# First chunks of x and of the projections rounded on chip, zero products ahead of the first tile

**Profiler page.** The page is one execution under the profiler, slowest core; times in us unless marked ns, Lnnn a source line. Parts: engine busy times, 40 slices in busy tenths (PEclk is TensorE's granted clock), DMA queues, the critical chain, the costliest instruction groups (busy, mean ns, idle before and its releaser), DMA issues.

```text
span 611.7 us, 9119 instructions; the slowest of 8 cores (606.7 to 611.7 us)
## 1 busy us (share of the span) xinstructions
PE 587.8 (96%) x2680; PEld 263.6 (43%) x2680; DVE 423.0 (69%) x689; ACT 201.2 (33%) x374; POOL 378.7 (62%) x341
## 2 busy tenths in 40 slices
PE   3799999999999999999999999999999999999995
PEld 1244444444444444444444444444444444444442
DVE  1369323577779777768777777777777769876775
ACT  0234934447842322232233223322320014400243
POOL 9200899400082197999999989989515495614950
PEclk9888999999999999999999999999999999999999
DMA  8999461599930101423423413324423739874433
GB/s 100 157 168 229 164 233 34 168 302 289 247 79 2 69 3 68 153 66 110 158 62 110 150 49 130 104 95 153 149 104 115 263 137 316 318 264 137 173 138 138
DMA packets 45105, 90.25 MB, mean 148 GB/s; under 512 B 19328, under 2 KB 26496, under 8 KB 41728
## 3 DMA queue, kind: packets, MB, share of 16 engines
q1 hardware_dynamic: 36464, 58.47, 29.6%
q0 software_dynamic: 8448, 30.94, 20.0%
q10 hardware_dynamic: 144, 0.26, 0.1%
HBM read 60.82 MB, written 23.59 MB: 138 GB/s over the span
## 4 chain that ended last, share of the span: by engine, by line
PE 93%; DMA 3%; DVE 1%; issue 1%; POOL 1%; ACT 1%; DVEq 0%; ACTq 0%; POOLq 0%
PE P L580 46%; PE P L871 24%; PE P L315 9%; PE P L467 9%; PE P L349 5%; DMA proj<-projT 3%; PE P L382 1%; POOL xf L80 0%; POOL proj L80 0%; ACT hact L617 0%; PE P L282 0%; PE P L284 0%; DVE hact L633 0%; ACT junk L766 0%; DVE xsum L204 0%
## 5 line engine op out<-in xcount | busy, mean ns | idle before, releaser
L580 PE MATMUL P<-x1t,ring 128*128 128x512 bf16 x768 | 181.6, 379 | 2.6 <-DVE ebuf L599 1.4
L204 POOL TENSOR_TENSOR ring<-ring 128x512 bf16<-128x512 bf16 x120 | 135.1, 1159 | 12.9 <-DMA ring<-wgu 9.5
L580 PE MATMUL P<-xsum,ring 128*128 128x512 bf16 x576 | 140.0, 379 | 0.0
L580 PEld LDWEIGHTS P<-x1t,ring 128*128 128x128 bf16 x768 | 75.0, 98 | 93.6 <-issue 3.9
L204 POOL TENSOR_TENSOR stage<-stage 128x512 bf16<-128x512 bf16 x60 | 68.0, 1169 | 45.5 <-DMA stage<-wd 43.6
L580 PEld LDWEIGHTS P<-xsum,ring 128*128 128x128 bf16 x576 | 56.4, 98 | 68.0 <-issue 0.4
L871 PE MATMUL P<-tbuf,hact 128*128 128x512 bf16 x384 | 83.7, 379 | 0.0
L315 PE MATMUL P<-xf,proj 128*128 128x512 bf16 x256 | 64.9, 418 | 14.0 <-DMA proj<-projT 14.0
L871 PE MATMUL P<-tbuf,sbuf 128*128 128x512 bf16 x288 | 62.8, 379 | 0.0
L595 ACT ACTIVATE ebuf<-P 128x512 f32<-128x512 f32 x48 | 28.2, 588 | 101.0 <-PE P L580 101.0
L617 ACT ACTIVATE hact<-P 128x512 bf16<-128x512 f32 x48 | 28.6, 597 | 93.6 <-PE P L580 65.3
(11 more groups left out here) (89 smaller groups left out, 673.4 us busy)
## 6 DMA issues: line engine op xcount, KB each, us to landing
tbuf<-t_hbm SPq DMA_DIRECT2D x14, 1536.0 KB, 7.3
ring<-wgu POOLq DMA_DIRECT2D x12, 1024.0 KB, 5.3
xtok_sb<-xtok SPq DMA_DIRECT2D x16, 512.0 KB, 5.3
t_hbm<-stage SPq DMA_DIRECT2D x8, 896.0 KB, 4.6
stage<-wd POOLq DMA_DIRECT2D x12, 512.0 KB, 3.6
xf<-xfm POOLq DMA_DIRECT2D x16, 256.0 KB, 25.1
x_hbm<-x1k SPq DMA_DIRECT2D x16, 256.0 KB, 4.0
xres<-x_hbm SPq DMA_DIRECT2D x16, 256.0 KB, 6.7
```

What stands on the lines that cost most here:

```text
L204: out[o] = (p.mark(eng, lambda e: e.tensor_tensor(d, a, b, op), *toks, *behind),)
L580: fn = lambda e, dk=dk, lhsT=lhsT, rhs=rhs: e.matmul(bank(b), lhsT, rhs, start=(start and dk == 0), stop=(stop and dk == 3), skip_group_ch ...
```

**Timings so far.**

| | before |
|---|---|
| time, median of 3 | 614.08 us |
| profiled execution, its own time | 613.22 us |
| its span on the slowest core (core 6) | 611.7 us |
| spans of the eight cores | 606.7 to 611.7 us |
| mean granted clock of the cores | 0.988 to 0.997 |
| TensorE busy on core 6 | 587.8 us (96%) |
| VectorE / ScalarE / GpSimd busy | 423.0 / 201.2 / 378.7 us |

**Reference program.**

```python
ab = xis; AB = exp(xis)
def rfs(v):                                   # v: rows of 1024
    dot = v @ (ab[:, None] * proj_matrix).T   # 1024 random features
    corr = 0.5 * sum(v * v, -1)[..., None] * (ab * ab)
    return 1 / 32 * AB * exp(dot - corr)
attn = rfs(x) @ rfs(input_weights).T
x = layernorm(x + attn)
gate, up = x @ w_gate.T / 127, x @ w_up.T / 127      # hidden 3072
x = layernorm(x + (silu(gate) * up) @ w_down.T / 127)
```

**Change tried.** The first chunk of x and the first chunk of the projections are copied by SyncE's queue as float32 into a tile `raw` (it lies where features of tile 0 are written later). VectorE rounds one into `xf`, ScalarE the other into `proj`. GpSimd's queue starts with the second pair. The load of `xisc` stands behind the two copies in SyncE's queue, the first exponential of ScalarE behind its rounding. TensorE multiplies zeros (`junk`, the tile `mhalf` as weights, into bank 6, which is written anew later) ahead of steps 0, 2, 4 and 6 of the first unit: 8, 2, 4 and 9 products of 128x512.

```diff
--- before.py
+++ after.py
@@ -114,6 +114,7 @@
     iw = at("iw", 18, 8192, BF16)
     xf = at("xf", 34, NT * 4096, BF16)
     wt = at("wt", 66, 8192, BF16)
+    raw = at("raw", 82, 2 * 1024, F32)
     fe = at("fe", 82, NT * 4096, BF16)
     xtok = at("xtok_sb", 114, 4 * 1024, F32)
     sqw = at("sqw", 114, 8192, BF16)
@@ -147,10 +148,9 @@
     freed = {b: None for b in range(8)}
 
 
-    t_xis = p.dma("sync", "ld_xis", xisc[:, :], xisc_h[:, :])
     t_zero = p.mark("vector", lambda e: e.memset(lnst[:, 0:8], 0.0))
     t_half = p.mark("vector", lambda e: e.memset(mhalf[:, :], -0.5))
-    t_bias = p.mark("vector", lambda e: e.tensor_scalar_add(biasx[:, :], xisc[:, :], -LN32), t_xis)
+    t_zeros = p.mark("vector", lambda e: e.memset(junk[:, 0:512], 0.0))
 
 
     def load(name, dst, src, *tokens):
@@ -162,16 +162,22 @@
         o = t * 4096 + k * 1024
         ld_x[t, k] = load(f"ld_x{t}{k}", xf[:, o:o + 1024], xfm_h[:, o:o + 1024])
 
-    p.mark("scalar", lambda e: e.activation(lnst[:, 8:16], lnst[:, 0:8], AF.Exp), t_zero)
-
 
     def load_pj(g, k):
         o = g * 4096 + k * 1024
         ld_pj[g, k] = load(f"ld_pj{g}{k}", proj[:, o:o + 1024], projT_h[:, o:o + 1024])
 
-    for k in range(4):
+
+    fp = [p.dma("sync", "ld_raw0", raw[:, 0:1024], xfm_h[:, 0:1024]),
+          p.dma("sync", "ld_raw1", raw[:, 1024:2048], projT_h[:, 0:1024])]
+    t_xis = p.dma("sync", "ld_xis", xisc[:, :], xisc_h[:, :])
+    ld_x[0, 0] = p.mark("vector", lambda e: e.tensor_copy(xf[:, 0:1024], raw[:, 0:1024]), fp[0])
+    ld_pj[0, 0] = p.mark("scalar", lambda e: e.activation(proj[:, 0:1024], raw[:, 1024:2048], AF.Copy), fp[1])
+    t_bias = p.mark("vector", lambda e: e.tensor_scalar_add(biasx[:, :], xisc[:, :], -LN32), t_xis)
+    for k in range(1, 4):
         load_x(0, k)
         load_pj(0, k)
+    p.mark("scalar", lambda e: e.activation(lnst[:, 8:16], lnst[:, 0:8], AF.Exp), t_zero)
     for k in range(2):
         load_pj(1, k)
     for k in range(4):
@@ -319,11 +325,22 @@
         p.run("tensor", fn, *w)
         return None
 
+    def idle(n):
+
+        for _ in range(n):
+            p.run("tensor", lambda e: e.matmul(bank(6), mhalf[:, :], junk[:, 0:512], start=True, stop=True),
+                  t_half, t_zeros)
+
+
+    IDLE = {0: 8, 2: 2, 4: 4, 6: 9}
+
     def feat_part(t, rcs, banks, mid=None, at=6):
         toks = {}
         for dk in range(DK):
             if dk == at and mid is not None:
                 mid((banks[0] + 7) % 8)
+            if t == 0 and rcs[0] == 0:
+                idle(IDLE.get(dk, 0))
             for rc, b in zip(rcs, banks):
                 toks[rc] = feat_mm(rc, dk, t, b)
         return t, rcs, banks, toks
```

**Forecast.** The prediction took TensorE to bound the kernel, busy for 587.8 of 611.7 us. Its terms, 1.0 us from the earlier fourth pair and 1.55 from the clock, summed to 2.5 us: 614.1 to 611.6 us, range 609.2 to 613.8.

**Outcome.** The edit hardly moved the run time (-0.24%).

The changed kernel took 612.70 us (median; 612.29 to 613.24), the kernel before 614.21 us in the same session (613.40 to 614.77). Executions in which several cores ran at a clearly lower clock than usual (one of the nine here, 687.0 us) are left out of the ranges, ratios and means of this document. The ratio is 0.9976, with a 95% interval of 0.9965 to 0.9986: faster by 1.5 us, a small difference but clear of the noise. The profiled execution took 612.7 us.

A forecast was written before the change was run, and what follows sets the result against it.

The forecast's parts named there:

- The term of the loads: At the kernel's start, the fourth pair of chunks was to land earlier, counted as 1.0 us.
- Whatever the fourth pair gains should reach the end: Behind the fourth pair TensorE waits for no load any more, so its products' gain should reach the kernel's end.
- the clock's share: Nine zero products in the wait ahead of the fourth pair should leave the clock up: 3.44 to 1.89 us, 1.55 us.
- they end before the pair lands: Ahead of the fourth pair, nine zero products at about 0.22 us fill 2 us and end before its landing.
- start the stream of chunks earlier: At the start, GpSimd begins with the second pair, so the chunk stream starts roughly 0.5 to 1 us earlier.
- load the first pair at less cost to the DMA engines: Plain copy of the first pair at 428 GB/s, against rounding loads' read 284, saves some 1 us of engine time.
- The two roundings delay only the first pair, which does not set the end: At the start, rounding the first pair on chip delays only that pair and not the end; no cost counted.
- a throttle that comes earlier or on more cores: Strongest way to slower: added activity brings the throttle, costing 4 us and more, to about 615.8 us; slower had 0.08.

**Why the forecast of faster was right, and where its sum was off.**

The forecast was a gain of 2.5 us, to 611.6 us, made up of 1.0 us from the loads and 1.55 us from the clock. Measured was 1.5 us, to 612.7 us. The term of the loads was wrong, that of the clock came out.

**The main cause: TensorE's clock at the fourth pair of chunks.** The first unit of tile 0 needs four pairs of chunks, and ahead of the fourth TensorE paused for 1.7 to 3.0 us before the change. On two of eight cores the granted clock then fell to 0.50 (1.2 GHz), and the eight products of the pair took about 3.5 us instead of 1.89. Nine products of zeros ahead of the fourth pair, with all loads as before, made the kernel faster by themselves: ratio 0.9981 (0.9969 to 0.9993). All 23 zero products without the new loads gave 0.9980 (0.9969 to 0.9990), and the whole change 0.9976 (0.9965 to 0.9986). In one profile of each kernel, the fourth pair was slow on 8 of 24 cores where the nine zero products were missing (2 before, 4 with the loads alone, 2 with the first eight zeros alone) and on 1 of 32 where they were there.

The Trainium skill, page "TensorE: Matmul & The Clock Gate", Part 1, says that the array's clock is gated down to 1.2 GHz by default and that activity releases it. The trace agrees: on core 6 of the kernel before the granted clock was 0.50 from 22 to 24 us, behind a pause of 2.96 us, and 1.00 again from 26 us on, while products ran.

**Why 1.6 us on a few cores is 1.2 to 1.5 us of the kernel's time.** The metric is the slowest of eight cores. On the chip on which the zeros alone and the loads alone were measured, the mean span over all cores and executions was 608.62 us before, 608.05 us with the nine zero products and 608.00 us with all 23, that is 0.6 us less. The mean of the slowest core was 611.29, 610.13 and 609.79 us, 1.2 and 1.5 us less. Of all core spans, 16.5% were 610.5 us or more before, 5.0% and 1.0% with the zeros, 18.2% with the loads alone. Without the nine zeros, six of the twelve profiled cores whose fourth pair began at 21.6 us or later also lost the clock there, and two of the twelve earlier ones; the zeros take away that sum. The mean fits too: losing on average 1.4 us on 8 of 24 cores is an estimate of 0.5 us per core.

**"Whatever the fourth pair gains should reach the end": held.** In the profiles of the five kernels that were measured to split up the change, 584.4 to 585.5 us passed from the first product behind the fourth pair to the end of the span, on 26 of the 27 cores that did not lose the clock near 70 us (see the last section); on the other one, 586.5 us, the clock was still low at the start of that stretch. What the fourth pair gains is not lost later.

**The prediction put the clock's share at 1.55 us: the step held, the closeness of the number is in part luck.** With all 23 zeros and nothing else the slowest core's mean span fell by 1.5 us, with the nine alone by 1.2 us. The prediction took one core of one profile that loses the clock as the rule. In fact about one core in three lost it, and a price for one core turned into a gain of the kernel only because the slowest of eight cores sets the time. Its step "they end before the pair lands" held only in part: with the nine zeros alone, four of eight cores went from the zeros to the fourth pair without a wait, though at no measurable cost (the pair began at 20.86 us in the mean, against 20.95 us before).

**The prediction put 1.0 us on an earlier fourth pair: this term was mis-sized, it measured 0.** SyncE's queue was to start the stream of chunks earlier and to load the first pair at less cost to the DMA engines. With the new loads alone the ratio was 1.0000 (0.9988 to 1.0012), and the fourth pair's products began at a mean of 21.09 us, against 20.95 us in the kernel before. SyncE did issue at 1.06 us, and GpSimd issued the fourth pair's projections at 4.35 instead of 5.38 us, the forecast microsecond. But they landed no earlier: from issue to landing core 6 took 16.5 us before and 17.2 us after. The DMA share of the first 8 us rose only from 0.60 to 0.67 on the slowest cores profiled, and from 8 us on the engines are full with or without the change. An estimate from a plain load's 428 GB/s late in the kernel was no price for a raw chunk here: the raw pair had landed only at 6.8 to 8.6 us, while the chunks behind it were already under way. So the failed step is that an earlier issue means an earlier landing. What took back the lead between issue and landing was not isolated.

**"The two roundings delay only the first pair, which does not set the end": half right.** The first exponential had moved behind the rounding, so that ScalarE's table load, 1.28 us, came after the raw projections had landed. The first pair's products began at 9.3 to 11.1 us instead of 8.5 to 10.0. On three of eight cores (2, 3, 5) products and zero products then ran without a pause up to the end of the fourth pair, so that the rounding and the zeros did stand on the path. With the exponential back in front, the first pair came 1.1 us earlier in the mean of the cores and the fourth 0.2 us; the ratio was 0.9972 (0.9960 to 0.9983), not separable from that of the change. The Trainium skill, page "ScalarE: Activation LUTs", section "What ACT_TABLE_LOAD costs", gives about 1283 ns for the load, as the trace shows, and a drain of about 1380 ns on top; the trace of core 1 shows none behind the load, since the rounding began at 9.13 us, right behind a load that ran from 7.83 us.

**The way to the other side, a throttle that comes earlier or on more cores, showed itself in part.** In the session of the main measurement cores 4 to 7 had stretches at 0.81 both before and after, but the first lasted some 8 us before and some 14 us after, and cores 2 and 3 had two short ones, of 4 to 5 us, after the change only. This is one profile of each kernel. One row each of core 6, from 30 to 45 us, before and after:

```profile
30.00:45.00 15.00, 15.00 (x65) 6.49 (x64) 9.13 (x12) 5.89 (x9) 0.00 (x0) 0.90 1.09 166
```

```profile
30.00:45.00 15.00, 14.91 (x58) 6.25 (x58) 9.38 (x13) 5.89 (x9) 0.00 (x0) 0.81 1.10 165
```

Mean clock 0.90 against 0.81, 65 products against 58. From the end of the fourth pair to the end of the span, cores 4 to 7 took 586.0 to 586.4 us before and 586.9 to 587.1 us after, about 0.8 us more. The forecast had 4 us and more for this case. That the change causes it is not shown: the experiments ran on chips where no profile had a stretch at 0.81. The Trainium skill, page "TensorE: Matmul & The Clock Gate", Part 1, tells of a limiter that takes a whole die to 13/16 of the clock under dense products on three or more of its cores and holds it while the load lasts, and that operands of zeros do not trip it. The 0.81 on all of cores 4 to 7 agrees with the size and with the whole die; cores 2 and 3 without 0 and 1, and stretches that ended while products went on, do not agree. No run here isolates what zeros do.

**What to carry to other kernels.**

Where TensorE waits for loads at the start, read on every core how long the products behind the wait take: 3.5 us instead of 1.9 for the same eight is a clock that fell, and a few products of zeros in the pause that the load leaves anyway can hold it. Here those ahead of the last wait did all that could be measured. Count them so that they end before the load lands, and weigh the gain by the slowest core rather than by the mean. Issuing chunks 1 us earlier into DMA engines that were about to be full did not bring the last chunk forward here. ScalarE's table load stood in the way as long as it waited behind a load; ahead of it, it cost nothing and the first pair came 1.1 us earlier, without a gain that could be told from the noise.

**What the hardware showed that was not expected.**

- TensorE's clock fell after pauses of 2.13 us (changed kernel, core 1, behind 2.1 us of zero products) and 2.55 us, and held after one of 3.26 us. Nine zero products are thus no guarantee: 31 of 32 cores kept the clock.
- The same drop exists at a second place, and the slowest cores still lose there. Early in the features of the input weights TensorE waits for ScalarE's copy `sbc` of summed squares. In the experiments this wait was 2.0 us on all 40 cores profiled, and on 13 of them the clock fell behind it; so the length of the wait does not decide it here either. With the nine zeros alone, 13 products took 4.65 us behind it on core 6 and 2.97 us on core 0. The cores with the drop took 585.9 to 587.2 us from the fourth pair to the end, about 1.4 us above the mean of the others, and in all three profiles there with the nine zeros (610.0 to 610.2 us) the slowest core was one of them. Two stretches of core 1 of the kernel before:

```profile
70.00:72.00 2.00, 2.00 (x8) 0.80 (x7) 1.65 (x3) 1.32 (x2) 2.00 (x2) 0.72 0.00 0
72.00:74.00 2.00, 2.00 (x6) 0.61 (x5) 1.04 (x2) 1.71 (x3) 1.44 (x3) 0.50 0.01 4
```

- Before and after the change, the first pair's eight products took 3.2 to 3.6 us on every core on which they can be told apart, about twice the 1.89 us of the later pairs, also behind the eight zeros, which took 3.6 us themselves. Yet the row of core 6 from 8 to 16 us in the earlier trace rows gives a granted clock of 1.00. At the start of a kernel the length of the products tells the clock, and the row can miss it.
- In every profile some of the cores, mostly half, got their chunks more slowly. In the kernel before, cores 0, 3, 4 and 6 moved 144 to 150 GB/s from 8 to 20 us and began the fourth pair at 21.7 to 22.1 us; the others moved 156 to 161 GB/s and began it at 19.8 to 20.2 us.
- The stretches at 0.81 appeared in the profiles of only one of the three sessions, and the kernel before took 614.2 us there and 613.1 and 612.8 us in the others. Such differences are as large as the effect of the change, so only ratios within a session count.
